# Second layer of a two-layer decoder: flips of four batches' cross units one slot later, and the norm steps moved to other slots

## What was changed

Batches are numbered from 0 in the code. In the second layer the cross units of batches 1 to 4 (`LATER`) are flipped at n + 4 and multiplied at n + 5; their yx, after_x, sx and norm_x move with them: yx, sz and after_x by one slot, sx and norm_x by two, and for batch 4 after_x, sx and norm_x move two, two and one slots more. The norm jobs of self-attention batches 3 to 6 (`wide`) are spread over more slots: ya and after_a one later, sa and norm_a two later, xx up to three later. Those of batch 7 (`final`) start two slots earlier and stand in adjoining slots, so that they precede the after_x of batch 4. The buffer of exponentials of each unit is no longer its number modulo 4 but the one given up earliest, in both layers. On TensorE a unit's value matmuls stand at the end of the slot whenever they belong to an "x" unit (before: whenever the slot scores an "x" unit), also in both layers. No instruction is added or left out.

```diff
--- before.py
+++ after.py
@@ -46,6 +46,8 @@
 X_SCALE = XD ** -0.5
 FLIP_LAG = 3
 VALUE_LAG = 4
+
+LATER = range(1, 5)
 RING = 4
 PAIRED = (True, True)
 
@@ -80,6 +82,7 @@
         self.ring = nth % RING
         self.turn, self.side, self.side_nth = None, None, None
         self.bank, self.before = None, None
+        self.place, self.over, self.later = None, None, 0
 
 
 class Job:
@@ -137,10 +140,26 @@
             u.side = "s" if layer or u.kind == "a" else "v"
             u.side_nth = sides[u.side]
             sides[u.side] += 1
-            slots[u.nth + FLIP_LAG].flipped = u
-            slots[u.nth + VALUE_LAG].valued = u
+            u.later = int(layer == 1 and u.batch in LATER)
+            slots[u.nth + FLIP_LAG + u.later].flipped = u
+            slots[u.nth + VALUE_LAG + u.later].valued = u
     lay_scores(layer, units, slots)
+    lay_probs(units)
     return units, slots
+
+
+def lay_probs(units):
+
+    last = {i: None for i in range(RING)}
+
+    def given_up(i):
+        u = last[i]
+        return -1 if u is None else u.nth + (FLIP_LAG + u.later if u.turn is not None else 1)
+
+    for u in units:
+        u.place = min(last, key=given_up)
+        u.over = last[u.place]
+        last[u.place] = u
 
 
 def lay_scores(layer, units, slots):
@@ -212,20 +231,32 @@
             free = at(1)
             put(jobs, free, "va", k)
             out = last + 3
+
+            wide, final = 3 <= k < BATCHES - 1, k == BATCHES - 1
+            if final:
+                out = last + 1
             put(jobs, out, "ta", k)
-            put(jobs, out + 1, "ya", k)
-            put(pool, out + 2, "after_a", k)
-            put(stats, out + (3 if k < BATCHES - 1 else 2), "sa", k)
-            put(pool, out + (4 if k < BATCHES - 1 else 2), "norm_a", k)
-        put(jobs, min(out + 5, slot_of(layer, "x", k, 0) - 1), "xx", k)
+            put(jobs, out + (2 if wide else 1), "ya", k)
+            put(pool, out + (3 if wide else 1 if final else 2), "after_a", k)
+            put(stats, out + (5 if wide else 2 if final else 3), "sa", k)
+            put(pool, out + (6 if wide else 2 if final else 4), "norm_a", k)
+        put(jobs, min(out + (8 if layer and wide else 5), slot_of(layer, "x", k, 0) - 1), "xx", k)
         end = slot_of(layer, "x", k, 3) + VALUE_LAG + 1
+        if layer and k in LATER:
+            end += 1
         put(jobs, end, "yx", k)
-        put(pool, end + 1, "after_x", k)
+
+        behind = int(layer == 1 and k == LATER[-1])
+        put(pool, end + 1 + 2 * behind, "after_x", k)
         if layer:
             put(stats, end, "sz", k)
             if k < BATCHES - 1:
-                put(stats, end + 2, "sx", k)
-                put(pool, end + 3, "norm_x", k)
+                space = 1 if k in LATER else 0
+                put(stats, end + 2 + space + 2 * behind, "sx", k)
+                put(pool, end + 3 + space + behind, "norm_x", k)
+    for row in jobs.values():
+        if layer:
+            row.sort(key=lambda what: what not in (("ta", BATCHES - 1), ("ya", BATCHES - 1)))
     return jobs, stats, pool
 
 
@@ -522,7 +553,7 @@
                 before = FLIPS[layer][u.turn - len(banks)]
                 pe.wait_ge(flip_out_sem(s, before), before.side_nth + 1)
             for i in range(GROUP):
-                last = nc.tensor.transpose(banks[u.turn % len(banks)][0:keys, i * P:(i + 1) * P], probs[:, u.ring, i, 0:keys], ident)
+                last = nc.tensor.transpose(banks[u.turn % len(banks)][0:keys, i * P:(i + 1) * P], probs[:, u.place, i, 0:keys], ident)
             last.then_inc(s["flipped"], 1)
 
         def value_bank(layer, u):
@@ -655,7 +686,7 @@
                 pe.wait_ge(in_null, 16)
             for slot in ALL_SLOTS[layer]:
 
-                late = slot.scored and slot.scored.kind == "x"
+                late = slot.valued and slot.valued.kind == "x"
                 if slot.valued and not late:
                     pe_unit_values(pe, layer, s, slot.valued)
                 if slot.begun:
@@ -813,10 +844,12 @@
 
             keys, scores = keys_of(layer, u), scores_of(layer, u)
             act.wait_ge(s["maxed"], u.nth + 1)
-            if u.nth >= RING and flips(layer, UNITS[layer][u.nth - RING]):
-                act.wait_ge(s["flipped"], UNITS[layer][u.nth - RING].turn + 1)
+            if u.over and flips(layer, u.over):
+                act.wait_ge(s["flipped"], u.over.turn + 1)
+            elif u.over:
+                act.wait_ge(s["summed_a"], u.over.own + 1)
             for i in range(GROUP):
-                last = nc.scalar.activation(probs[:, u.ring, i, 0:keys], scores[:, i, :], ACT.Exp, bias=negmax[:, u.ring, i:i + 1])
+                last = nc.scalar.activation(probs[:, u.place, i, 0:keys], scores[:, i, :], ACT.Exp, bias=negmax[:, u.ring, i:i + 1])
             last.then_inc(s["probs"], 1)
 
         def act_unit_flip_out(act, layer, s, u):
@@ -968,15 +1001,15 @@
         def dve_unit_inverse(dve, layer, s, u):
 
             dve.wait_ge(s["probs"], u.nth + 1)
-            nc.vector.tensor_reduce(xsum[:, u.ring, :], probs[:, u.ring, :, 0:keys_of(layer, u)], axis=AX_X, op=ALU.add)\
+            nc.vector.tensor_reduce(xsum[:, u.place, :], probs[:, u.place, :, 0:keys_of(layer, u)], axis=AX_X, op=ALU.add)\
                 .then_inc(s["summed"], 1)
             dve.wait_ge(s["summed"], u.own + 1)
-            nc.vector.reciprocal(xinv[:, u.ring, :], xsum[:, u.ring, :]).then_inc(s["inverted"], 1)
+            nc.vector.reciprocal(xinv[:, u.place, :], xsum[:, u.place, :]).then_inc(s["inverted"], 1)
 
         def dve_unit_sum(dve, layer, s, u):
 
             dve.wait_ge(s["probs"], u.nth + 1)
-            nc.vector.tensor_reduce(sums_a[:, u.group * GROUP:(u.group + 1) * GROUP], probs[:, u.ring, :, :], axis=AX_X, op=ALU.add)\
+            nc.vector.tensor_reduce(sums_a[:, u.group * GROUP:(u.group + 1) * GROUP], probs[:, u.place, :, :], axis=AX_X, op=ALU.add)\
                 .then_inc(s["summed_a"], 1)
 
         def dve_own_values(dve, layer, s, k):
@@ -1360,9 +1393,9 @@
 
         def gp_scale_probs(gp, layer, s, u):
 
-            part = probs[:, u.ring, :, 0:keys_of(layer, u)]
+            part = probs[:, u.place, :, 0:keys_of(layer, u)]
             hold(gp, s["inverted"], u.own + 1)
-            gp.tensor_tensor(part, part, xinv[:, u.ring, :].unsqueeze(2).to_broadcast([P, GROUP, keys_of(layer, u)]), ALU.mult)\
+            gp.tensor_tensor(part, part, xinv[:, u.place, :].unsqueeze(2).to_broadcast([P, GROUP, keys_of(layer, u)]), ALU.mult)\
                 .then_inc(s["scaled"], 1)
 
         def gp_after_a(gp, layer, s, k):
```

## The computation

```python
x = _layernorm(x + _L0_attn_ref(x, ...))
x = _layernorm(x + _L0_xattn_ref(x, ctx_1024, ...))
x = _layernorm(x + _L0_ffn_ref(x, ...))
x = _layernorm(x + _L1_attn_ref(x, ...))              # 16 heads of 8
x = _layernorm(x + _L1_xattn_ref(x, ctx_1024, ...))   # 16 heads of 64, 77 + 1 keys
x = _layernorm(x + _L1_ffn_ref(x, ...))               # 16 experts, top 2
```

```python
def stable_layernorm(x, g):
    x = x / max(x, axis=-1)
    return (x - mean(x)) * rsqrt(var(x) + EPS) * g
x = stable_layernorm(x, g_in); q = x @ Wq; k, v = split(ctx @ Wkv)   # one null key and value added
out = softmax(q k^T * SCALE) v
return stable_layernorm(out @ Wo, g_out)
```

## Where the time went without the edit

| | |
|---|---|
| time, median of 3 runs | 588.47 us (585.55 to 589.05) |
| the profiled execution: its own time, its span | 591.38 us, 589.6 us |
| TensorE matmul / weight load busy | 493.8 us (84%) / 355.8 us (60%) |
| VectorE / ScalarE / GpSimd busy | 301.0 (51%) / 289.6 (49%) / 207.5 us (35%) |
| mean granted TensorE clock | 0.888 of full speed |
| first layer's attention | up to about 215 us |
| second layer's attention | about 305 to 507 us |
| chain that ended last, by engine | PE 58%, DVE 13%, ACT 10%, issue 9%, POOL 7% |

### One profiled run, no edit

How to read it: one execution, slowest core, us unless ns; L and a number is a source line. 1 busy time by engine, 2 the same in 40 slices (tenths; PEclk the granted TensorE clock), 3 DMA queues, 4 the chain that set the end, 5 groups by cost and what they waited for, 6 DMA issues and landing times.

```text
span 589.6 us, 10548 instructions
## 1 busy us (share of the span) xinstructions
PE 493.8 (84%) x3348; PEld 355.8 (60%) x3348; DVE 301.0 (51%) x873; ACT 289.6 (49%) x947; POOL 207.5 (35%) x384
## 2 busy tenths in 40 slices
PE   3989879899999998798985748787887878689993
PEld 3855544677777675645844636565666556456662
DVE  0333333665656766220318547656566634467882
ACT  1454454757767753345154437665555544223330
POOL 2000010333323443150053035555456555553543
PEclk9699999999999999879997558967868768879997
DMA  8900000000000000011511100000000000000000
GB/s 311 379 7 1 1 2 0 2 2 2 2 1 1 2 2 1 1 36 46 165 46 51 79 0 3 1 0 1 3 0 1 1 2 1 0 1 10 9 7 11
DMA packets 12210, 17.55 MB, mean 30 GB/s; under 512 B 897, under 2 KB 9729, under 8 KB 11777
## 3 DMA queue, kind: packets, MB, share of 16 engines
q1 hardware_dynamic: 11650, 15.89, 7.8%
q0 software_dynamic: 512, 1.05, 0.6%
HBM read 14.58 MB, written 2.36 MB: 29 GB/s over the span
## 4 chain that ended last, share of the span: by engine, by line
PE 58%; DVE 13%; ACT 10%; issue 9%; POOL 7%; DMA 1%; DVEq 0%; POOLq 0%; SPq 0%; ACTq 0%
PE bank L455 49%; PE bank L525 6%; ACT probs L819 5%; ACT k_a L865 2%; DVE negmax L958 2%; POOL rstd L1328 1%; DMA attn_sb<-attn 1%; POOL z L1341 1%; PE bank L639 1%; ACT mixt_x L834 1%; POOL ve L1327 1%; POOL r L1338 1%; DVE r_sum L1255 1%; POOL z L1400 1%; PE bank L614 0%
## 5 line engine op out<-in xcount | busy, mean ns | idle before, releaser
L819 ACT ACTIVATE probs<-bank,negmax 128x128 f32<-128x128 f32 (+2 forms) x512 | 136.6, 360 | 71.6 <-DVE negmax L958 71.5
L958 DVE TENSOR_REDUCE negmax<-bank 128x4 f32<-128x512 f32 (+2 forms) x128 | 73.4, 580 | 58.4 <-PE bank L455 58.1
L1365 POOL TENSOR_TENSOR probs<-probs,xinv 128x308 f32<-128x308 f32 (+1 forms) x64 | 44.9, 705 | 109.7 <-DVE xinv L974 109.7
L525 PE MATMUL bank<-const_sb,probs 128*128 128x128 f32 (+2 forms) x384 | 65.7, 298 | 11.9 <-POOL probs L1365 11.2
L455 PE MATMUL bank<-xt_a,attn_sb 128*128 128x128 f32 x384 | 61.2, 317 | 9.0 <-DMA attn_sb<-attn 4.4
L455 PEld LDWEIGHTS bank<-xt_a,attn_sb 128*128 128x128 f32 x384 | 57.5, 230 | 12.8 <-issue 5.0
L525 PEld LDWEIGHTS bank<-const_sb,probs 128*128 128x128 f32 (+2 forms) x384 | 44.4, 142 | 32.8 <-POOL probs L1365 13.9
L826 ACT COPY probs_t<-bank 128x512 f32<-128x512 f32 (+1 forms) x64 | 37.8, 590 | 45.5 <-PE bank L525 45.4
L455 PE MATMUL bank<-g_x,xt_x 128*128 128x308 f32 (+1 forms) x128 | 53.5, 504 | 1.6 <-ACT xt_x L856 1.3
L455 PE MATMUL bank<-ctx_all,ffn_sb 128*128 128x308 f32 x128 | 44.6, 467 | 6.4 <-ACT k_a L865 2.1
L455 PE MATMUL bank<-probs_t,v_x 77*64 77x128 f32 (+1 forms) x512 | 45.4, 302 | 5.3 <-ACT probs_t L826 2.3
(11 more groups left out here) (184 smaller groups left out, 742.3 us busy)
## 6 DMA issues: line engine op xcount, KB each, us to landing
cross_sb<-cross SPq DMA_DIRECT2D x2, 2113.5 KB, 14.7
w_sb<-w SPq DMA_DIRECT2D x16, 256.0 KB, 4.5
ffn_sb<-ffn SPq DMA_DIRECT2D x1, 1672.0 KB, 6.8
attn_sb<-attn SPq DMA_DIRECT2D x2, 512.0 KB, 6.7
attn_sb<-attn SPq DMA_DIRECT2D x1, 772.0 KB, 17.9
slots_dram<-hidden SPq DMA_DIRECT2D x1, 640.0 KB, 18.5
outs_dram<-slot_out SPq DMA_DIRECT2D x2, 320.0 KB, 3.4
out<-cur_x SPq DMA_DIRECT2D x8, 64.0 KB, 1.5
```

Source lines behind the costliest of these rows:

```text
L525: last = nc.tensor.transpose(banks[u.turn % len(banks)][0:keys, i * P:(i + 1) * P], probs[:, u.ring, i, 0:keys], ident)
L819: last = nc.scalar.activation(probs[:, u.ring, i, 0:keys], scores[:, i, :], ACT.Exp, bias=negmax[:, u.ring, i:i + 1])
L958: nc.vector.tensor_reduce(negmax[:, u.ring, :], scores_of(layer, u), axis=AX_X, op=ALU.max, negate=True)\
L1365: gp.tensor_tensor(part, part, xinv[:, u.ring, :].unsqueeze(2).to_broadcast([P, GROUP, keys_of(layer, u)]), ALU.mult)\
```

## A guess before measuring

It took in-order waiting on GpSimd and VectorE in the second layer as the bound; 9.5 + 2.6 + 2 - 5, about 9 us of 588.5, gave 579.5 us, 80% between 569 and 589.

## On the chip

Run time went up by 2.6%.

The changed kernel takes 602.86 us (median of 10 runs, 596.34 to 603.97); the kernel before, run beside it, takes 587.9 us (580.96 to 589.7). The ratio is 1.0256, 95% interval [1.0215, 1.0298]: about 15 us slower.

The account below looks back on a forecast made before the run.

Parts of the forecast that it names:

- 60% of both waits are removed, 9.5 us: TensorE's 11.2 us on scaled exponentials and 5.2 us on mixt_x, 310 to 500 us: about 60% goes, 9.5 us.
- fewer holes hold the clock longer, 2 us: Second layer: fewer holes on TensorE should hold its granted clock at the upper level longer, gaining 2 us.
- the last batch's earlier norms take away 2.64 us: Second layer's last batch: earlier norms remove the 2.64 us wait ahead of its transpose, counted as 2.6 us.
- new collisions: GpSimd's norm_a directly ahead of another batch's after_x, and batch 5's yx one slot behind batch 4's norm_x: 5 us lost.
- The way to the other side: GpSimd's norm_a and after_x back to back delay the scaling, VectorE waits in yx for norm_x: about 594 us; slower 0.11.

## Looking back

### Why the prediction was wrong

The prediction was 579.5 us, between 569 and 589, faster by over 1% with a chance of 0.58. Measured was 602.86 us.

**The main cause.** The later flips took TensorE past its wait for the scaled exponentials, straight into the next in-order wait with the same cause: the transpose xa of batches 5 to 7 needs the copy "take", which stands on GpSimd behind the output norm after_x of batches 0 to 2. Three holes of 3.5 to 4.1 us came of it, where before there had been a wait of about 2 us for the exponentials and one of 0.6 to 1.0 us for mixt_a. With the take moved three slots forward, and nothing else, the median went from 602.86 to 587.0 us, and the ratio from 1.0256 to 0.9907, which leaves out the five slower runs of ten. Without the change's tail part the same edit took the kernel from 597.86 us (1.0157) to 581.32 us (0.9886), every run counted. The same edit in the kernel before measured 1.000. So it is the meeting of the later flips with the place of the take that costs, not either alone. (The later flips and the wider spread of the norms of batches 3 to 6 were always tried together, so what the spread does by itself is not shown.)

**What it cost, term by term.** A batch of cross-attention ends with y_x, VectorE's copy of its output out of PSUM. From the y_x of batch 0 to that of batch 3 it took 75.7 us with the change but for its tail part, 55.4 us with the take moved as well, and 68.6 us in the kernel before. The holes therefore cost some 20 us: 8.0 us lie ahead of the three transposes xa, where the holes are, and 12.3 us behind them, up to the next y_x. Behind two of the three xa the same matmuls took 17.6 and 17.4 us at a mean granted clock of 0.65 and 0.67 with the hole, and 12.3 us at 1.00 with the take moved. So the larger part of the cost is the clock behind a hole. The kernel before, too, ran at 0.66 to 0.73 behind its two shorter waits; the later flips alone did not free it of that. With 24 more matmuls in place of each hole, whose results nobody reads, these stretches took 12.2 us three times out of three, and the ratio fell from 1.0256 to 1.0181 (their intervals overlap a little, up to 1.0235) although the filling was 11.5 us longer than what it filled. That the changed kernel's usual executions look like this is inferred from their mean clock, 0.869 to 0.874. The one that was profiled had 0.887 and took 597.68 us; there two of the holes were followed by 13.8 and 13.9 us at 0.88 and the third by 16.7 us at 0.71, and its middle was no slower than before (67.3 us against 68.6).

**The step "60% of both waits are removed, 9.5 us".** This is the step that failed. Both are waits of TensorE, for the scaled exponentials and for the copy mixt_x. The first did leave four flips (11.2 us in all before, 7.5 after, and the 7.5 stand from 450 us on). The prediction stopped there: it did not ask where TensorE would stand next. The take was not in it, though for batches 6 and 7 it lies in the very next slot behind after_x; the new waits for it are 3.5, 3.6 and 4.1 us. The part on mixt_x was wrong outright: from 310 to 515 us it was 5.8 us before and 6.8 after.

**The step "fewer holes hold the clock longer, 2 us".** It had the sign wrong, because the holes became fewer but longer. In ten of twelve executions the mean clock was 0.869 to 0.874, against 0.885 to 0.893 in most executions of the kernel before. The clock was the right thing to count, and far larger than the 2 us: the moved take lifted it to 1.00 in the middle of the layer.

**The step "the last batch's earlier norms take away 2.64 us".** That wait went, as said (with the norms left in place and the flips later it was 7.23 us). But the norms stand in three slots side by side, and the scaling waited behind them for 1.06, 2.54 and 1.70 us, the transpose ta 2.25 us for its input. Without the tail part the ratio was 1.0157 instead of 1.0256. With the take moved it was 0.9886 against 0.9907, which is not told apart, though over all ten runs of each the medians were 581.32 and 587.0 us. So this part carries a share of the loss in the kernel as it stands, about 1%, and what it costs with the take moved is open. The prediction had given back 5 us for new collisions, and the first that it named is here: norm_a of batch 7 directly ahead of after_x of batch 4. Its size was about right (67.9 us from batch 3 to the last, 62.7 before).

**What was not counted at all.** The new choice of buffers and the new place of the value matmuls act in the first layer too. They were taken as free; alone they measured 1.0079 [1.0045, 1.0114]. No row shows where: the first layer took 183.7 us with and without them, and the second layer's stretches differ by 0.1 us; but the two profiled executions took nearly the same time, 591.01 and 591.38 us, so they could not show it. This share is measured and not explained, and which of the two makes it was not tried.

**The way to the other side** that the prediction named, GpSimd's norms back to back and VectorE waiting for batch 4's norm, at 594 us, had the right engine and the right kind (the holes only move), but it looked for the new hole at the scaling and not at the take, and left out what a longer hole does to the clock. VectorE did not wait for that norm: ahead of batch 5's y_x it stood 3.26 us for TensorE.

### What to carry to other kernels

When a wait is removed from an engine that runs its list in order, look up the next instruction in that list whose input comes from the same late producer: if it stands within the time that was won, the wait only moves, and both have to be cleared in one change (here 1.000 with the take moved alone, 1.0157 with the flips later, 0.9886 with both, the last two without the tail part). Count the holes of TensorE by their length and not only by their sum, and price the clock of the stretch behind each: here a batch with two short ones took 22.8 to 23.1 us and one with one long hole 24.3 to 26.7 us, but 20.6 to 24.0 us in an execution whose clock held up better.

### What the runs showed of the hardware

The granted clock of TensorE was at one of its two levels, 1.2 and 2.4 GHz (the same 8 matmuls on k_a: 2.08 us and 1.16 us), and fell behind holes. With the tail part left out, holes of 3.5 to 4.1 us were each followed by 17.4 to 17.8 us for a stretch that takes 12.2 us at the upper level; in the profile of the changed kernel two holes just as long (3.48 and 3.55 us) were followed by only 13.8 to 13.9 us. So what the same hole costs behind it differed by 4 us between executions. That this makes the whole kernel's spread (596.34 to 603.97 us, the faster ones at the higher mean clock) is likely, and not shown. Shorter waits were followed by both levels as well: in the kernel before, the four transposes of a flip took 1.07 us behind a wait of 1.94 us in one batch, and in the next, at 404.85 us, 0.63 us behind a wait of 1.94 us:

```profile
382.11 1.07 PE L525 MATMUL bank<-const_sb,probs 128*78 128x128 f32 x4 [1.94 <-POOL probs L1365]
```

The page "TensorE: Matmul & The Clock Gate" of the Trainium skill, section "HAM oscillation — how this bites in real kernels", warns of idle gaps between bursts of matmuls because the clock halves behind them; the traces here agree (2.08 us against 1.16 us). The filled hole shows the reverse: with 24 more matmuls in it, whose results nobody reads, the stretch behind it stayed at the upper level three times out of three, and the ratio fell from 1.0256 to 1.0181, some 4.4 us, with more work done.
